# A layer-norm chain with its steps set further apart, its means taken from accumulated sums and its variances from ScalarE

## The edit

The chain's steps get new ticks: after the start 0 they were at 1 to 16 and are now at 2 to 25. The three pairs of statistics passes and their aggregation on VectorE go. The sum for each mean is accumulated by the VectorE instruction that makes the data (the last add, the step with beta, the residual), GpSimd turns it into a negative mean, and ScalarE squares the centred data with an accumulated sum, twice into a scratch tile and once into `sq`, whose maximum is needed as before. The first two squares are new; the third was there. The scaled and rounded result is now written into `acc` in place, after the store of `acc`, and `acc` is free one step later. The weight chunks are summed from tick 92 to 186 (before: 24 to 150) and quantized from 197 to 307 (before: 161 to 287), in four 1 KB buffers instead of two. The loads of `xv`, the first loads of x (now issued by ScalarE) and the last steps of the second stage have other ticks too.

```diff
+C_SQ_A, C_D1, C_D2, C_SQ_B, C_RES, C_OUT, C_SQ, C_MAX, C_X3, C_K3, C_KOUT = 2, 4, 6, 9, 12, 14, 15, 17, 21, 23, 25
...
-T_ABS = 24
-T_TOT = T_ABS + 2 * NW + 3
-T_QUANT = T_TOT + 6
+ABS_AT = {92 + 3 * c // 2: c for c in range(NW)}
+T_TOT = max(ABS_AT) + 4
+QUANT_AT = {T_TOT + 7 + 7 * c // 4: c for c in range(NW)}
...
         @block.sync
-                k = LN_AT.get(tick + 3)
+                k = LN_AT.get(tick + 5)
...
         @block.gpsimd
-                q = CHAIN_AT.get(tick - 1)
-                    E.wait_ge(s_sa, q + 1)
-                    step(E.tensor_scalar(cols["t1"][0:P, q:q + 1], mv_a[0:P, q, 1:2], LN_EPS, None, ALU.add))
+                q = CHAIN_AT.get(tick)
+                    E.wait_ge(s_add, ADDS[LAST[q]])
+                    E.tensor_scalar(cols["nma"][0:P, q:q + 1], cols["sua"][0:P, q:q + 1], -1.0 / D, None, ALU.mult).then_inc(s_na, 1)
+                q = CHAIN_AT.get(tick - C_SQ_A)
+                    E.wait_ge(s_sqa, q + 1)
+                    step(E.tensor_scalar(cols["t1"][0:P, q:q + 1], cols["va"][0:P, q:q + 1], 1.0 / D, LN_EPS, ALU.mult, ALU.add))
                     E.tensor_tensor(cols["ra"][0:P, q:q + 1], cols["t1"][0:P, q:q + 1], nhalf[0:P, 0:1], ALU.pow).then_inc(s_ra, 1)
...
         @block.vector
-                    E.tensor_tensor(acc[0:P, q % NACC, :], acc[0:P, q % NACC, :], pr[0:P, m % 3, :], ALU.add).then_inc(s_add, 1)
+                    if m == LAST[q]:
+                        E.scalar_tensor_tensor(acc[0:P, q % NACC, :], acc[0:P, q % NACC, :], 1.0, pr[0:P, m % 3, :], ALU.mult, ALU.add,
+                                               accum_out=cols["sua"][0:P, q:q + 1]).then_inc(s_add, 1)
+                    else:
+                        E.tensor_tensor(acc[0:P, q % NACC, :], acc[0:P, q % NACC, :], pr[0:P, m % 3, :], ALU.add).then_inc(s_add, 1)
...
-                q = CHAIN_AT.get(tick)
-                    E.wait_ge(s_add, ADDS[LAST[q]])
-                    held[q, 0] = stats(lambda h: acc[0:P, q % NACC, 512 * h:512 * h + 512], P)
...
                     E.scalar_tensor_tensor(acc[0:P, q % NACC, :], acc[0:P, q % NACC, :], cols["ra"][0:P, q:q + 1], beta[0:P, :],
-                                           ALU.mult, ALU.add).then_inc(s_d2, 1)
+                                           ALU.mult, ALU.add, accum_out=cols["sub"][0:P, q:q + 1]).then_inc(s_d2, 1)
...
         @block.scalar
+                q = CHAIN_AT.get(tick - C_SQ_A)
+                    E.wait_ge(s_na, q + 1)
+                    E.activation(junk[0:P, :], acc[0:P, q % NACC, :], AF.Square, bias=cols["nma"][0:P, q:q + 1],
+                                 accum_out=cols["va"][0:P, q:q + 1]).then_inc(s_sqa, 1)
+                q = CHAIN_AT.get(tick - C_SQ_B)
+                    E.wait_ge(s_nb, q + 1)
+                    E.activation(junk[0:P, :], acc[0:P, q % NACC, :], AF.Square, bias=cols["nmb"][0:P, q:q + 1],
+                                 accum_out=cols["vb"][0:P, q:q + 1]).then_inc(s_sqb, 1)
...
-                q = CHAIN_AT.get(tick - 10)
+                q = CHAIN_AT.get(tick - C_OUT)
                         E.wait_ge(s_p3, q + 1)
                         E.dma_start(out=x2_d[128 * t:128 * t + 128, :], in_=acc[:, q % NACC, :]).then_inc(s_x2st[q % NACC], 16)
-                    E.wait_ge(s_rc, q + 1)
+                q = CHAIN_AT.get(tick - C_SQ)
+                    E.wait_ge(s_nc, q + 1)
                     if q:
-                        E.wait_ge(s_k3, q)
-                    E.activation(sq[0:P, :], acc[0:P, q % NACC, :], AF.Square, bias=cols["nmu"][0:P, q:q + 1]).then_inc(s_sqr, 1)
-                q = CHAIN_AT.get(tick - 14)
+                        E.wait_ge(s_mx, q)
+                    E.activation(sq[0:P, :], acc[0:P, q % NACC, :], AF.Square, bias=cols["nmu"][0:P, q:q + 1],
+                                 accum_out=cols["vc"][0:P, q:q + 1]).then_inc(s_sqr, 1)
+                q = CHAIN_AT.get(tick - C_X3)
                     E.wait_ge(s_ab, q + 1)
-                    E.activation(sq[0:P, :], acc[0:P, q % NACC, :], AF.Identity, bias=cols["bm"][0:P, q:q + 1],
+                    if CHAIN_TILE[q] != HALO:
+                        E.wait_ge(s_x2st[q % NACC], x2st_done(q))
+                    E.activation(acc[0:P, q % NACC, :], acc[0:P, q % NACC, :], AF.Identity, bias=cols["bm"][0:P, q:q + 1],
                                  scale=cols["am"][0:P, q:q + 1]).then_inc(s_x3, 1)
```

More of the change, by code:

```diff
@@ L96 @@
 FT = HC * (NP + LAG)
-TAIL = 8
+TAIL = 12
 def y_done(p, tt):
@@ L229, in build_program @@
     s_mm, s_wtp, s_w1, s_mtr, s_sbc, s_wmm = (semaphore(n) for n in ("mm", "wtp", "w1", "mtr", "sbc", "wmm"))
[L231 to L235, removed]
+    s_ev, s_sqa, s_sqb, s_sqr, s_x3, s_rnd, s_wab, s_wtc, s_wrnd, s_tap, s_silu, s_yev = (
+        semaphore(n) for n in ("ev", "sqa", "sqb", "sqr", "x3", "rnd", "wab", "wtc", "wrnd", "tap", "silu", "yev"))
+    s_x1b, s_mvv, s_hx, s_bn, s_prod, s_add, s_d1, s_d2, s_p3, s_mx, s_k3 = (
+        semaphore(n) for n in ("x1b", "mvv", "hx", "bn", "prod", "add", "d1", "d2", "p3", "mx", "k3"))
     s_wsum, s_wcl, s_wq8, s_st1, s_st2, s_and, s_max, s_fold, s_hmx, s_diag, s_qi, s_qc, s_mvy, s_yad = (
         semaphore(n) for n in ("wsum", "wcl", "wq8", "st1", "st2", "and", "max", "fold", "hmx", "diag", "qi", "qc", "mvy", "yad"))
-    s_ini, s_pl, s_rv, s_ra, s_rb, s_rc, s_ab, s_wsc, s_hS, s_yab = (
-        semaphore(n) for n in ("ini", "pl", "rv", "ra", "rb", "rc", "ab", "wsc", "hS", "yab"))
+    s_ini, s_pl, s_rv, s_na, s_nb, s_nc, s_ra, s_rb, s_ab, s_wsc, s_hS, s_yab = (
+        semaphore(n) for n in ("ini", "pl", "rv", "na", "nb", "nc", "ra", "rb", "ab", "wsc", "hS", "yab"))
     def v_rows(t):
@@ L297, in _ @@
         def _(E):
[L298 to L307, removed]
             for k in range(NSTART):
-                load_x(k + 4)
                 E.wait_ge(s_x1b, k + 1)
@@ L365, in _ @@
                     E.dma_start(out=xt[0:tile_p(t), q % 2, :], in_=token_rows(x_d, t, 0)).then_inc(s_xt[q % 2], 16)
-                c, odd = divmod(tick - (T_ABS - 7), 2)
-                if 0 <= c < NW and not odd:
+                c = ABS_AT.get(tick + 5)
+                if c is not None:
                     if c >= NWF:
@@ L371, in _ @@
                     E.dma_start(out=wf[:, c % NWF, :], in_=w_chunk(c)).then_inc(s_wld[c % NWF], 16)
-                c, odd = divmod(tick - (T_QUANT - 5), 2)
-                if 0 <= c < NW and not odd:
+                c = QUANT_AT.get(tick + 4)
+                if c is not None:
                     if c >= NWF:
@@ L380, in _ @@
                 for k in range(2):
-                    if tick == (T_QUANT + 2 * NW + 5, USTART[NU - 1] + 1)[k]:
-                        for s in range(2):
-                            E.wait_ge(s_wst[s], 16 * HC)
+                    if tick == (T_QEND + 9, USTART[NU - 1] + 1)[k]:
+                        for s in range(4):
+                            E.wait_ge(s_wst[s], 16 * (NW // 4))
                         if k:
@@ L407, in _ @@
                         E.dma_start_transpose(out=k3w[p % 2][:, :, 0:nr], in_=k3_d[PT0[p]:PT0[p] + nr, :]).then_inc(s_k3w[p % 2], 16)
-                y = Y_AT.get(tick - F0 + 6)
+                y = Y_AT.get(tick - F0 + 4)
                 if y is not None:
@@ L478, in _ @@
-                q = CHAIN_AT.get(tick - 9)
+                    E.wait_ge(s_sqa, q + 1)
+                    step(E.tensor_scalar(cols["t1"][0:P, q:q + 1], cols["va"][0:P, q:q + 1], 1.0 / D, LN_EPS, ALU.mult, ALU.add))
+                    E.tensor_tensor(cols["ra"][0:P, q:q + 1], cols["t1"][0:P, q:q + 1], nhalf[0:P, 0:1], ALU.pow).then_inc(s_ra, 1)
+                q = CHAIN_AT.get(tick - C_D2)
                 if q is not None:
                     P = tile_p(CHAIN_TILE[q])
-                    E.wait_ge(s_sc, q + 1)
-                    step(E.tensor_scalar(cols["t3"][0:P, q:q + 1], mv_c[0:P, q, 1:2], LN_EPS, None, ALU.add))
+                    E.wait_ge(s_d2, q + 1)
+                    E.tensor_scalar(cols["nmb"][0:P, q:q + 1], cols["sub"][0:P, q:q + 1], -1.0 / D, None, ALU.mult).then_inc(s_nb, 1)
@@ new lines, in _ @@
+                q = CHAIN_AT.get(tick - C_SQ_B)
+                if q is not None:
+                    P = tile_p(CHAIN_TILE[q])
+                    E.wait_ge(s_sqb, q + 1)
+                    step(E.tensor_scalar(cols["t2"][0:P, q:q + 1], cols["vb"][0:P, q:q + 1], 1.0 / D, LN_EPS, ALU.mult, ALU.add))
+                    step(E.tensor_tensor(cols["rb"][0:P, q:q + 1], cols["t2"][0:P, q:q + 1], nhalf[0:P, 0:1], ALU.pow))
+                    E.tensor_scalar(cols["cres"][0:P, q:q + 1], cols["nmb"][0:P, q:q + 1], cols["rb"][0:P, q:q + 1], None, ALU.mult).then_inc(s_rb, 1)
@@ new lines, in _ @@
+                q = CHAIN_AT.get(tick - C_RES)
+                if q is not None:
+                    P = tile_p(CHAIN_TILE[q])
+                    E.wait_ge(s_p3, q + 1)
```

(80 more changed lines are left out.)

54 lines of the change are left out of this document (20 added, 34 removed).

## The computation

```
x [4, 8192, 1024]
xn = layernorm(x)
v  = xn @ value_W.T
g  = sigmoid(xn @ gate_W.T)                      # nine gates of 1024
a  = sum over nine shifts s of roll(v, -s) * g_s
a  = layernorm(a) * gamma + beta                 # the chain's first statistics
x  = x + layernorm(a)                            # its second
h  = bit_linear(layernorm(x), w1)                # its third; act_quant per token, ternary weights
h  = silu(depthwise_conv1d(h, 3 taps))
x  = x + layernorm(bit_linear(h, w2))
act_quant(x) = clip(round(x * 127 / max|x|), -128, 127) / (127 / max|x|)
weight_quant(w) = clip(round(w / mean|w|), -1, 1) * mean|w|
```

## Where the time went without the edit

| | before |
|---|---|
| time, median of 3 runs | 2398.38 us (2396.61 to 2398.93) |
| the profiled execution | 2401.07 us, span 2399.5 us |
| spans of the eight cores | 2377.1 to 2399.5 us |
| busy: TensorE, VectorE, ScalarE, GpSimd | 2130.8, 1720.0, 997.1, 434.6 us |
| HBM read and written | 308.03 and 86.02 MB |

### One profiled run, no edit

One profiled execution on the slowest core, in us unless ns is written; L12 is line 12 of the kernel. 1 busy time (PEld: TensorE's weight loads), 2 busy tenths in 40 slices (PEclk: granted clock), 3 DMA queues, 4 the chain that ended last, 5 costly groups with the idle time before them and its releaser, 6 DMA issues.

```text
span 2399.5 us, 34528 instructions; the slowest of 8 cores (2377.1 to 2399.5 us)
## 1 busy us (share of the span) xinstructions
PE 2130.8 (89%) x10242; PEld 1006.1 (42%) x10242; DVE 1720.0 (72%) x2524; ACT 997.1 (42%) x1360; POOL 434.6 (18%) x789
## 2 busy tenths in 40 slices
PE   3998989988889878999889855699999999999998
PEld 1343334433334333444334322355555555555553
DVE  3245356577756878777876788987887887788773
ACT  0234334444434444545433355444444444444430
POOL 1001001233311343112332123101010010100111
PEclk9999999999889999999899988899999999999999
DMA  9899999987659877798665512101112202111112
GB/s 217 230 242 275 252 246 284 318 269 264 202 163 294 281 269 235 268 284 295 231 203 206 186 66 63 52 24 50 49 36 51 66 27 58 50 35 46 36 54 70
DMA packets 183717, 392.73 MB, mean 164 GB/s; under 512 B 82504, under 2 KB 90952, under 8 KB 176876
## 3 DMA queue, kind: packets, MB, share of 16 engines
q1 hardware_dynamic: 149068, 283.53, 39.4%
q10 hardware_dynamic: 32592, 86.03, 10.0%
q0 software_dynamic: 1872, 20.97, 5.3%
HBM read 308.03 MB, written 86.02 MB: 164 GB/s over the span
## 4 chain that ended last, share of the span: by engine, by line
PE 31%; DVE 19%; issue 17%; DMA 16%; POOL 10%; ACT 5%; DVEq 1%; ACTq 0%; POOLq 0%; SPq 0%
PE ps L961 10%; PE ps L1014 10%; PE ps L976 8%; DMA xv<-x_tm 6%; DMA v_dram<-gr 5%; DVE cv L613 3%; DMA vr<-v_dram 3%; DVE hs L776 3%; PE ps L951 3%; DVE st L541 2%; ACT gr L821 2%; DVE acc L607 2%; DVE cv L598 1%; ACT sq L896 1%; ACT cv L848 1%
## 5 line engine op out<-in xcount | busy, mean ns | idle before, releaser
L961 PE MATMUL ps<-gate_t,x1T 128*128 128x512 bf16 x4608 | 1045.7, 390 | 111.0 <-ACT gr L821 90.1
L961 PEld LDWEIGHTS ps<-gate_t,x1T 128*128 128x128 bf16 x4608 | 458.1, 100 | 697.6 <-issue 189.6
L976 PE MATMUL ps<-k3w,m_t 128*128 128x386 bf16 (+1 forms) x2816 | 524.7, 332 | 91.2 <-DVE cv L613 90.6
L1014 PE MATMUL ps<-m_t,hs 128*128 128x512 fp8e4 x2048 | 489.3, 379 | 0.0
L821 ACT ACTIVATE gr<-ps 128x1024 bf16<-128x1024 f32 (+1 forms) x297 | 297.6, 1019 | 411.2 <-PE ps L961 202.5
L976 PEld LDWEIGHTS ps<-k3w,m_t 128*128 128x128 fp8e4 x2816 | 275.5, 100 | 331.2 <-issue 149.9
L848 ACT ACTIVATE cv<-ps,cw_s 128x384 f32<-128x384 f32 (+1 forms) x352 | 201.0, 571 | 426.1 <-PE ps L976 395.5
L593 DVE TENSOR_TENSOR pr<-gr,vr 128x1024 bf16<-128x1024 bf16 (+1 forms) x264 | 180.5, 684 | 219.5 <-ACT gr L821 190.4
L598 DVE SCALAR_TENSOR_TENSOR cv<-ps,cw_s,cv 128x384 f32<-128x384 f32 (+1 forms) x352 | 211.0, 599 | 161.3 <-ACT cv L848 161.2
L607 DVE TENSOR_TENSOR acc<-acc,pr 128x1024 f32<-128x1024 f32 (+1 forms) x264 | 321.3, 1217 | 0.1
L1014 PEld LDWEIGHTS ps<-m_t,hs 128*128 128x128 bf16 x2048 | 200.0, 98 | 205.5
(11 more groups left out here) (88 smaller groups left out, 1433.7 us busy)
## 6 DMA issues: line engine op xcount, KB each, us to landing
vr<-v_dram SPq DMA_DIRECT2D x288, 256.0 KB, 6.8
wf<-w_prep SPq DMA_DIRECT2D x128, 512.0 KB, 9.8
gate_t<-gw_dram SPq DMA_DIRECT2D x27, 2048.0 KB, 11.8
gate_t<-gate_prep POOLq DMA_DIRECT2D x9, 2048.0 KB, 19.9
gw_dram<-gate_t ACTq DMA_DIRECT2D x9, 2048.0 KB, 18.1
xt<-x_tm SPq DMA_DIRECT2D x32, 512.0 KB, 7.5
x_dram<-acc ACTq DMA_DIRECT2D x32, 512.0 KB, 6.2
xt<-x_dram SPq DMA_DIRECT2D x32, 512.0 KB, 4.8
```

Of the source, the lines that this page charges most:

```text
L961: mm = E.matmul(ps[0:P, u + h, :], gate_stationary(t, kc), gate_t[:, unit % 2, kc, 512 * h:512 * h + 512], start=(kc == 0), stop=(kc == DC ...
L976: mm = E.matmul(ps[:, 4 + f % 3, 0:w], m1_t[:, hc, 128 * kc:128 * kc + 128], k3w[p % 2][:, kc, 0:w], start=(kc == 0), stop=(kc == DC - 1))
L1014: mm = E.matmul(ps[:, u + h, :], hs[p % 3][:, kc, 128 * tt:128 * tt + 128], m2_t[:, kc, 512 * h:512 * h + 512], start=(kc == 0), stop=(kc ...
```

## A guess before measuring

TensorE was taken to bound the kernel nearly everywhere; some 60 us of idling, perhaps 15 from the clock, 45 at the second stage's start and about 5 in the first group made about 125 us: 2275 us, range 2215 to 2345 us.

## Measured

The edit saved 6.9% of the run time.

The kernel takes 2233.86 us (median of 4 runs, 2231.25 to 2234.24) against 2398.65 us for the kernel before beside it: ratio 0.9312, 95% interval 0.9296 to 0.9328. The forecast was 2275 us with a range of 2215 to 2345 us, so the direction and the range held and the gain, 165 us, came out a third larger than the 123 us that were forecast. All times and ratios here are of fast runs: some executions of a kernel are some per cent longer, with a lower granted clock on one die or both, and are left out.

The account below looks back on a forecast made before the run.

Parts of the forecast that it names:

- most of this waiting: ScalarE's waits for GpSimd, 148 us before c_scm and 106 us before c_nmu: most of the 254 us should go.
- the first stage: Before w1's first matmul: some 60 us of idling back, perhaps 15 from the clock, about 5 from 60 to 420 us.
- the distance: In the chain: consumers of GpSimd's results set two to four ticks further on, removing most of ScalarE's 254 us of waiting.
- the lighter VectorE: Six statistics passes per tile leave VectorE, 135 us over 33 tiles; ScalarE gains two squares, 76 us.
- the start of the second stage: Between w1's and w2's first matmuls: VectorE loses about 31 us of statistics, ScalarE its waits; 45 us gained.
- the first group: From 60 to 420 us, with 33 us idle: a gain of about 5 us.
- the 88 us from 420 to 1320 us: TensorE's idle time there, 73 us of it waiting for ScalarE's sigmoid; some 60 us were to come back.
- Clock: Granted clock, 0.90 to 0.95 in four stretches: less idling gives perhaps 15 us more.
- nothing changes where TensorE is busy nearly all the time: From 1620 to 2390 us TensorE is busy 754 of 770 us, and no change was expected there.
- The way to a slower kernel: Beside chains, denser weight chunks and acc's reuse after its store make ScalarE late again: about 2415 us; slower 0.05.

## Review

### Why the prediction was right, and what it sized wrongly

**The cause.** The forecast said that ScalarE, which works in order, sits in the chain's ticks until GpSimd is done, and that setting the steps apart takes most of this waiting away. That is what happened: the kernel became faster mainly because ScalarE no longer stands in its queue, in front of the sigmoids that free PSUM, until GpSimd has a column of the chain ready (c_nmu, the negative mean that the third square needs, and c_scm, the last column made before the scaling). With the chain's steps set apart and the statistics still on VectorE (busy 872 us in the first stage, 876 us with the old chain), the kernel's ratio to the one before was 0.9434. With the whole chain put back and only the rest of the change left it was 0.9874, with the complete change 0.9312. In the first stage alone that is 1299.0 us with the old chain, 1205.1 us with its steps apart and 1177.8 us with the whole change. Where the steps were apart, the scaled result also lay in `acc` instead of `sq`; the old chain with its last three steps three to five ticks later and the result in `acc` reached only 0.9766, so the place of the result can hardly be the cause. The wait is plain in the trace of the kernel before; a timeline around one square, the idle time before an instruction and its releaser in brackets:

```profile
841.79 0.54 ACTq L886 DMA_DIRECT2D x_dram<-acc  x1
...
842.45 0.64 POOL L484 TENSOR_SCALAR c_nmu<-mv_c 128x1 f32<-128x1 f32 x1 [0.16 <-POOL c_rc L483]
...
843.23 1.15 ACT L890 ACTIVATE sq<-acc,c_nmu 128x1024 f32<-128x1024 f32 x1 [5.30 <-POOL c_nmu L484]
...
844.29 1.00 ACT L821 ACTIVATE gr<-ps 128x1024 bf16<-128x1024 f32 x1
845.19 1.23 ACT L874 ACTIVATE wf<-wf,exps_s,ws 128x1024 f32<-128x1024 f32 x1
...
845.44 13.97 PE L961 MATMUL ps<-gate_t,x1T 128*128 128x512 bf16 x64 [0.82 <-ACT gr L821]
...
846.33 1.01 ACT L821 ACTIVATE gr<-ps 128x1024 bf16<-128x1024 f32 x1
```

ScalarE is idle 5.30 us, and the sigmoid at 844.29, which needs nothing of the chain, comes behind the square; TensorE waits 0.82 us for it. TensorE's total wait for the sigmoid was 85.7 us with the old chain, 8.7 us with its steps set apart, 0.3 us with the whole change.

The forecast overlooked a third wait of the same kind. At the chain's last step ScalarE issues the store of the quantized tile `kb`, and for that it waits until VectorE has made `kb`, one tick earlier; the profile books this before the next sigmoid. In the kernel before:

```profile
ACT gr L821 <- DVE kb L697: 49.0, 17, 6.5
```

With the old chain put back it was 46.4 us, with the steps apart and the statistics still on VectorE 1.7 us.

The Trainium skill ("Perfetto Trace Analysis", section "Optimization Strategy") advises to find the gaps on the engine that one optimizes for, and then the semaphore that it waits on and the instruction that will update it. The trace agrees: TensorE's gaps of 90.1 us end with the sigmoid. But here one step back was not enough: TensorE's gaps lead to ScalarE, which was 42% busy, and only ScalarE's own waits lead to GpSimd and the ticks of the chain.

**Two cures for one wait.** The forecast told of two gains, the distance and the lighter VectorE, and booked the second only at the start of the second stage. In the whole kernel they overlap: beside the rest of the change, the distance alone brought 4.4 points (a point is one per cent of the time before), the new arithmetic at the old distance 4.3, both together 5.6. The arithmetic takes away part of the same waits, because the mean comes out of the instruction that makes the data and GpSimd has it long before the square: with it at the old ticks ScalarE's wait for c_nmu was gone, while that for c_scm stayed at 133 us. With that arithmetic, the old ticks and VectorE loaded with unused statistics, the ratio was 0.9646 (0.9566 to 0.9726), between the old chain's 0.9874 and the 0.9443 without the unused statistics; so both the shorter waits and VectorE's relief count, but the interval is too wide to give each its share. Once the steps are apart, the relief (with the rest of the new arithmetic) is worth 1.2 points (0.9434 to 0.9312).

**The first stage was sized too small: 80 us forecast, 136 us measured.** Setting the steps apart is worth 94 of these 136 us (1299.0 to 1205.1), the new arithmetic behind it 27 (to 1177.8), for which the forecast had nothing here, and the rest of the change 15 (1314.1 to 1299.0). Idle time of TensorE: 65 us were to come back, 5 of them in the first group, and 94 came (120.2 to 26.0 us). The forecast left 28 of the 88 us from 420 to 1320 us in place; nearly nothing of the waits for the sigmoid stayed. Clock: 15 us were set, 42 came, since the same 5283 matmuls were busy 1193.9 us at a mean granted clock of 0.95 and 1151.8 us at 0.99 (1.00 is the upper of its two levels, 2.4 GHz). In the kernel before the clock was lower where TensorE had idled (0.93 from 780 to 960 us, with 26 us idle of 180; 1.00 from 1080 to 1140 us, with under 1 us idle of 60), so idle time and clock came back together. First group: from 60 to 420 us TensorE did 1577 matmuls instead of 1471, and with the weight chunks put back alone the whole kernel lost 0.9 points, some 22 us (0.9403 against 0.9312, of 2398.65 us), or 35 us by the times as they stand, where 5 us were forecast. ScalarE's wait for `x1b`, 70.5 us from 60 to 420 us in the kernel before, is 3.1 us after and stays at 7.2 us with the weight chunks put back, so it went with the earlier loads of `xv` (or the later steps behind them) and not with the chunks.

**The start of the second stage was sized too large: 45 us forecast, 24.5 us measured** (199.3 to 174.8 us). The forecast added VectorE's statistics, 31 us, and some 14 us for ScalarE's waits. Each came to about half. Setting the steps apart, with the statistics still on VectorE, took this part from 199.2 to 191.9 us, and with the new arithmetic from 182.6 to 174.8 us: 7 to 8 us for the distance. The new arithmetic took it from 199.2 to 182.6 us with the steps close and from 191.9 to 174.8 us with the steps apart: 17 us, for 28 to 29 us less of VectorE's work (unused statistics beside the new arithmetic cost 9 us here, 191.3 against 182.6 us). So in this part the two gains add, but VectorE's work does not come back one for one: with the steps apart, its idle time there grew from 13.7 to 25.9 us when the statistics went. On the eight cores of each of these traces this part differs by 2.4 us at most. The wait for VectorE's taps is still TensorE's longest after the start (70.3 us).

**Two places the sum left out.** The forecast said that nothing changes where TensorE is busy nearly all the time, in the second stage behind its start. That was wrong: the part from w2's first matmul on went from 846.3 to 832.4 us. It came with the new ticks of the last steps or the loads, since it was there (832.4 to 832.9 us) in all the variants of the chain too; which of those ticks did it was not tried. The traces show where it is: TensorE's wait for VectorE's taps after that point fell from 13.6 to 2.8 us. And the first matmul came 7.6 us later, at 47.4 us, with the first loads of x issued by ScalarE; this too was read only from the traces, where all variants with these loads start at 46.9 to 49.4 us.

**The range held in part because errors offset each other.** The first stage brought 56 us more than forecast, the start of the second 20 us less, and the two places left out 6 us together.

**The way to a slower kernel did not come about.** Denser weight chunks and the reuse of acc behind its store were to make ScalarE late again; its wait for c_scm before the scaling is 16.8 us in the whole run, and TensorE's wait for the sigmoid 0.3 us, though ScalarE is busy 614.7 instead of 550.0 us in the first stage.

### What to carry to other kernels

When an engine that works in order serves both the main loop and a side chain, look for its idle time before the side chain's instructions: a wait of 5 us there delays everything queued behind it, even on an engine that is under half busy. It goes away either by setting the consumer later or by making its operand earlier; where both cure the same wait, their gains don't add (4.4 and 4.3 points here, 5.6 together). Such waits stand also before instructions that only issue a store. Lightening a busy engine beside them is worth something too, but less than its work: at the start of the second stage 28 us less of VectorE's work brought 9 us by itself, and 17 us with the rest of the new arithmetic.

### What the runs showed of the hardware

A sum accumulated on the way was nearly free on VectorE: the last add took 1218 ns with it, like the plain add before (1218 ns), and a separate instruction that reads the accumulator took 82 ns; on ScalarE the read took 192 ns behind a square of 1140 ns. The Trainium skill ("VectorE: DVE Perf Modes", section "Two Vector instructions with no wait between them") says that a VectorE operation which also writes out its accumulator is two instructions; the trace agrees. On ScalarE the trace shows two instructions as well.

A wait that is cured at one step can grow at another: with the old chain's scaling set three ticks later, and the two steps behind it four and five, ScalarE's wait for c_scm fell from 181 to 8 us, and its wait for c_nmu, an earlier step's column from the same GpSimd queue, rose from 116 to 170 us. Why it grew was not tried.
